# Spreads of a column over the partitions by a DRAM round trip in place of TensorE, and layer 2's sums on VectorE, in a four-layer graph attention kernel

### What is the reference?

```python
# layers 0 and 3: additive attention; k is a column that has to lie along the free axis
feat_proj = feats @ W + b
q = feat_proj @ q_w + q_b            # one number a node
k = feat_proj @ k_w + k_b
logits = q + jnp.swapaxes(k, 2, 1)
masked = logits + (1.0 - adj_mat) * -1e9
masked = jnp.where(masked >= 0, masked, 0.01 * masked)
out = softmax(masked) @ feat_proj + feats
# layer 1: one-head attention of width 256, masked, then layer norm
# layer 2: 8 heads of width 32, with a bias for each pair of nodes
a = x @ w_g[:D]
c = x @ w_g[D:]
scores = Q K^T / sqrt(32) + a[:, :, None] + c[:, None, :] + b_g + log(adjacency + 1e-9)
out = softmax(scores) V + x
```

### Which lines change?

Nineteen of the 24 whole-pair spreads leave TensorE. SyncE stores the column of the pair, 256 numbers that lie one to a partition and graph, to a row of DRAM, waits for it, and loads the row broadcast to all 128 partitions (1 KB each) into a new two-slot buffer, from which VectorE reads. From pair 4 on the exponentials of layer 2 give no row sum; VectorE reduces the exponentials instead, in one instruction for a step. Four of the copies of transposed probabilities of pairs 7 and 8 move from ScalarE to VectorE. The orders of all five engines, the order of all loads and the table of banks are new.

```diff
+BY_DMA = {"kb0": (2, 3, 4, 5, 6, 7), "cb2": (0, 1, 2, 3, 4, 5, 6), "kb3": (0, 1, 2, 3, 4, 5)}
+SUMMED = 4
...
+    "kb0": 2, "cb2": 2, "kb3": 2,
...
 SYNC_ORDER = """
-adj:0 table:0 w0:0 adj:1 xt:1 xt:2 wk1:0 w2q:0 x:0 x:1 adj:2 wq1:0 xt:3 w1c:0 xt:4 adj:3 x:2 rows2:0 w2k:0 xt:5
-rows1:0 w3:0 x:3 w2v:0 xt:6 x:4 adj:4 x:5 x:6 adj:5 y:0 xt:7 y:1 adj:6 x:7 y:2 adj:7 y:3 y:4 y:5 y:6 y:7 y:8
+table:0 w0:0 xt:1 wq1:0 adj:0 adj:1 wk1:0 w3:0 xt:2 x:0 x:1 w2v:0 w1c:0 w2k:0 rows1:0 rows2:0 xt:3 st_kb0:2 adj:2
+adj:3 ld_kb0:2 xt:4 w2q:0 x:2 st_kb0:3 xt:5 xt:6 x:3 ld_kb0:3 x:4 st_cb2:0 st_kb0:4 ld_cb2:0 st_cb2:1 ld_cb2:1 adj:4
+st_cb2:2 ld_kb0:4 ld_cb2:2 st_kb0:5 st_kb3:0 ld_kb3:0 st_cb2:3 ld_cb2:3 x:5 adj:5 st_kb3:1 x:6 ld_kb3:1 y:0 ld_kb0:5
+xt:7 adj:6 st_kb0:6 st_kb3:2 y:1 ld_kb3:2 ld_kb0:6 st_kb0:7 ld_kb0:7 st_kb3:3 st_cb2:4 ld_kb3:3 y:2 adj:7 ld_cb2:4 x:7
+st_cb2:5 ld_cb2:5 st_cb2:6 y:3 ld_cb2:6 st_kb3:4 ld_kb3:4 st_kb3:5 ld_kb3:5 y:4 y:5 y:6 y:7 y:8
```

The end of TensorE's order:

```diff
-qt2:6 ot2:4 kt2:6 v2:6 pt2_3:5 pt2_0:5 xt3:4 cb2:6 sc:6 pt2_1:5 xt2:7 p3:4 pt2_2:5 pv3:3 kt2:7 kb3:4 pv2:5 v2:7 qt2:7
-cb2:7 pt2_0:6 pt2_1:6 pt2_3:6 ot2:5 pt2_2:6 sc:7 pt3:4 xt3:5 pv2:6 pt2_2:7 pv3:4 p3:5 kb3:5 ot2:6 pt2_0:7 pt2_3:7
-pt2_1:7 pv2:7 pt2_2:8 pt2_0:8 pt3:5 xt3:6 pt2_1:8 ot2:7 pt2_3:8 pv3:5 pv2:8 p3:6 ot2:8 xt3:7 kb3:6 xt3:8 p3:7 p3:8
...
+pv3:3 xt2:6 pv2:4 pv1:7 ot2:4 v2:6 pt2_2:5 qt2:6 pt2_0:5 xt3:4 pt2_3:5 pt2_1:5 kt2:6 p3:4 xt2:7 sc:6 pv2:5 v2:7 ot2:5
+kt2:7 qt2:7 cb2:7 xt3:5 pt2_0:6 sc:7 p3:5 pt2_1:6 pt2_2:6 pt3:4 pt2_3:6 pv3:4 pt2_3:7 pv2:6 pt2_3:8 pt2_1:7 ot2:6
+pt2_0:7 pt2_2:7 pt2_2:8 pt2_0:8 pv2:7 pt2_1:8 xt3:6 pt3:5 pv2:8 pv3:5 ot2:7 ot2:8 p3:6 kb3:6 xt3:7 xt3:8 p3:7 p3:8
 pt3:6 kb3:7 kb3:8 pv3:6 pt3:7 pt3:8 pv3:7 pv3:8
 """
```

The end of VectorE's order:

```diff
+rinv3:4 sm2_1:6 sc1:7 sm2_3:6 y:4 p3c:5 rinv2:6 sc1:8 pt2_1c:7 o2:6 z3:5 pt2_0c:7 max3:5 pt2_0c:8 sm2_1:7 sm2_0:7
+pt2_1c:8 sm2_3:7 sm2_3:8 sm2_2:7 sm2_0:8 rinv3:5 lo3:6 rinv2:7 y:5 sm2_1:8 o2:7 sm2_2:8 qk3:6 rinv2:8 o2:8 z3:6 lo3:7
+max3:6 lo3:8 qk3:7 p3c:6 qk3:8 z3:7 z3:8 max3:7 max3:8 rinv3:6 p3c:7 p3c:8 rinv3:7 y:6 rinv3:8 y:7 y:8
 """
 
```

The spreads by DMA:

```diff
+def place_of(name, pair):
+
+    return pair - sum(p < pair for p in BY_DMA.get(name, ()))
...
+        spread_sb = {n: ring(f"spread_{n}", n, [G, P]) for n in BY_DMA}
+        columns_dram = {n: nc.dram_tensor(f"columns_{n}", [pairs, G * P], F32).ap() for n in BY_DMA}
...
+        def moves_before(name, pair):
+
+            return 2 * sum(p < pair and (pair - p) % RINGS[name] == 0 for p in BY_DMA[name])
+
+        def spread_of(name, pair, g):
+
+            if pair in BY_DMA[name]:
+                return at(spread_sb[name], pair)[:, g, :]
+            return bank_of(name, pair)[:, g * P:(g + 1) * P]
+
+        def spread_done(eng, name, pair):
+
+            if pair in BY_DMA[name]:
+                eng.wait_ge(spread[name][pair % RINGS[name]], 16 * (moves_before(name, pair) + 2))
+            else:
+                eng.wait_ge(made[name], place_of(name, pair) + 1)
 
...
+            def store_columns(name, src, src_done):
+
+                def emit(pair):
+                    ready(sp, src_done, pair)
+                    sp.dma_start(columns_dram[name][pair].rearrange("(g p) -> p g", p=P), at(src, pair)[:, :, 1], allow_slow_non_contiguous=True)\
+                      .then_inc(spread[name][pair % RINGS[name]], 16)
+                return emit
+
+            def load_spread(name):
+
+                def emit(pair):
+                    sp.wait_ge(spread[name][pair % RINGS[name]], 16 * (moves_before(name, pair) + 1))
+                    read_out(sp, drained[name], pair, name)
+                    sp.dma_start(flat(at(spread_sb[name], pair)), columns_dram[name][pair:pair + 1, :].broadcast_to([P, G * P]))\
+                      .then_inc(spread[name][pair % RINGS[name]], 16)
+                return emit
+
```

In ScalarE's `exponentials2`:

```diff
+                            sums = {} if pair >= SUMMED else {"accum_out": at(rsum2, pair)[:, g, h:h + 1]}
                             last = act.activation(at(te2, pair)[:, j, c, g, :], at(te2, pair)[:, j, c, g, :], ACT.Exp, scale=-1.0,
-                                                  bias=at(nmax2, pair)[:, j, c, g:g + 1],
-                                                  accum_out=at(rsum2, pair)[:, g, h:h + 1])
+                                                  bias=at(nmax2, pair)[:, j, c, g:g + 1], **sums)
```

In VectorE's `masked_logits`:

```diff
-                    ready(dve, made[f"kb{n}"], pair)
+                    spread_done(dve, f"kb{n}", pair)
...
-                                                        in0=bank_of(f"kb{n}", pair)[:, g * P:(g + 1) * P],
+                                                        in0=spread_of(f"kb{n}", pair, g),
```

In VectorE's `pair_biases2`:

```diff
-                ready(dve, made["cb2"], pair)
+                spread_done(dve, "cb2", pair)
...
-                                                    in0=bank_of("cb2", pair)[:, g * P:(g + 1) * P],
+                                                    in0=spread_of("cb2", pair, g),
```

New steps of VectorE, and what waits for them:

```diff
+            def head_sums2(j):
+
+                def emit(pair):
+                    ready(dve, exp2_done[j], pair)
+                    read_out(dve, s["rinv2"], pair, "small")
+                    gs = span(3, pair)
+                    dve.tensor_reduce(at(rsum2, pair)[:, gs, j::QUADS], at(te2, pair)[:, j, :, gs].rearrange("p c g n -> p g c n"),
+                                      AX_X, ALU.add).then_inc(s["sums2"], 1)
+                return emit
+
+            def copy_probs2(j):
+                def emit(pair):
+                    dve.wait_ge(drained[f"pt2_{j}"], pair)
+                    ready(dve, made[f"pt2_{j}"], pair)
+                    read_out(dve, made["pv2"], pair, "ptm2")
+                    dve.tensor_copy(at(ptm2, pair)[:, j, :, span(3, pair)],
+                                   bank_of(f"pt2_{j}", pair).rearrange("p (c g n) -> p c g n", c=C, g=G)[:, :, span(3, pair)])\
+                       .then_inc(drained[f"pt2_{j}"], 1)
+                return emit
+
             def inverse_sum2(pair):
-                for done in exp2_done:
-                    ready(dve, done, pair)
+                if pair >= SUMMED:
+                    dve.wait_ge(s["sums2"], max(sum_steps[f"sm2_{j}", pair] for j in range(QUADS)))
+                else:
+                    for done in exp2_done:
+                        ready(dve, done, pair)
                 read_out(dve, drained["ot2"], pair, "small")
                 gs = span(3, pair)
```

More of the change, by code:

```diff
@@ L71 @@
+xt:7 adj:6 st_kb0:6 st_kb3:2 y:1 ld_kb3:2 ld_kb0:6 st_kb0:7 ld_kb0:7 st_kb3:3 st_cb2:4 ld_kb3:3 y:2 adj:7 ld_cb2:4 x:7
+st_cb2:5 ld_cb2:5 st_cb2:6 y:3 ld_cb2:6 st_kb3:4 ld_kb3:4 st_kb3:5 ld_kb3:5 y:4 y:5 y:6 y:7 y:8
 """
 TENSOR_ORDER = """
-warm:0 sp0:0 cst:0 p0:0 p0b:0 sr0:0 kb0:0 p0:1 cst1:0 kb0:1 pt0:0 p0:2 pv0:0 comb:0 kb0:2 pt0:1 xt1:0 p0:3 pv0:1 tt1:0
-xt1:1 xc1:0 kb0:3 s1:0 tt1:1 pt0:2 sp3:0 pt1:0 xc1:1 pv1:0 s1:1 pt0:3 pv0:2 p0:4 pt1:1 xt1:2 pv0:3 pv1:1 tt1:2 xt2:0
-xc1:2 s1:2 qt2:0 kt2:0 xt1:3 v2:0 pt1:2 cb2:0 sc:0 xt2:1 tt1:3 xc1:3 pv1:2 qt2:1 pt2_2:0 kt2:1 pt2_3:0 v2:1 s1:3
@@ L77 @@
[L77 to L81, removed]
@@ L82 @@
-xt1:7 kt2:5 pv1:6 v2:5 tt1:7 xc1:7 qt2:5 pt2_3:4 s1:7 pt2_1:4 pt2_2:4 cb2:5 sc:5 pt1:7 xt2:6 pt2_0:4 pt3:3 pv1:7 pv2:4
-qt2:6 ot2:4 kt2:6 v2:6 pt2_3:5 pt2_0:5 xt3:4 cb2:6 sc:6 pt2_1:5 xt2:7 p3:4 pt2_2:5 pv3:3 kt2:7 kb3:4 pv2:5 v2:7 qt2:7
-cb2:7 pt2_0:6 pt2_1:6 pt2_3:6 ot2:5 pt2_2:6 sc:7 pt3:4 xt3:5 pv2:6 pt2_2:7 pv3:4 p3:5 kb3:5 ot2:6 pt2_0:7 pt2_3:7
-pt2_1:7 pv2:7 pt2_2:8 pt2_0:8 pt3:5 xt3:6 pt2_1:8 ot2:7 pt2_3:8 pv3:5 pv2:8 p3:6 ot2:8 xt3:7 kb3:6 xt3:8 p3:7 p3:8
+warm:0 sp0:0 p0:0 cst:0 p0b:0 sr0:0 kb0:0 p0:1 comb:0 pt0:0 kb0:1 sp3:0 pv0:0 p0:2 pt0:1 xt1:0 cst1:0 pv0:1 tt1:0
@@ new lines @@
+xc1:0 s1:0 xt1:1 p0:3 pt1:0 tt1:1 pv1:0 pt0:2 xc1:1 pv0:2 s1:1 xt1:2 p0:4 tt1:2 pt1:1 xt2:0 xc1:2 pv1:1 v2:0 pt0:3
+s1:2 qt2:0 pv0:3 kt2:0 xt1:3 pt1:2 xt2:1 sc:0 pv1:2 tt1:3 v2:1 xc1:3 kt2:1 s1:3 pt2_2:0 qt2:1 pt2_1:0 pt2_3:0 pt2_0:0
+sc:1 p0:5 pt1:3 xt2:2 pv2:0 pt2_2:1 pv1:3 ot2:0 v2:2 qt2:2 xt3:0 pt2_3:1 kt2:2 pt2_1:1 pt2_0:1 p3:0 sc:2 xt2:3 pv2:1
+ot2:1 v2:3 kt2:3 pt2_1:2 xt3:1 pt2_2:2 qt2:3 pt3:0 p3:1 pt0:4 pv3:0 pv0:4 pt2_3:2 pt2_0:2 xt1:4 sc:3 pv2:2 tt1:4 ot2:2
+xc1:4 s1:4 xt3:2 p0:6 pt3:1 pt0:5 p3:2 pt1:4 pv0:5 pv3:1 pt2_0:3 xt1:5 pv1:4 pt2_2:3 pt2_1:3 tt1:5 pt2_3:3 xc1:5 pv2:3
@@ new lines @@
+s1:5 ot2:3 pt3:2 pt0:6 p0:7 pt1:5 pv0:6 xt3:3 pv1:5 xt2:4 xt1:6 p3:3 v2:4 pv3:2 qt2:4 xc1:6 tt1:6 kt2:4 xt2:5 s1:6
+sc:4 pt0:7 qt2:5 pv0:7 pt1:6 v2:5 xt1:7 pt3:3 pv1:6 kt2:5 tt1:7 xc1:7 pt2_1:4 s1:7 sc:5 pt2_3:4 pt2_2:4 pt1:7 pt2_0:4
+pv3:3 xt2:6 pv2:4 pv1:7 ot2:4 v2:6 pt2_2:5 qt2:6 pt2_0:5 xt3:4 pt2_3:5 pt2_1:5 kt2:6 p3:4 xt2:7 sc:6 pv2:5 v2:7 ot2:5
+kt2:7 qt2:7 cb2:7 xt3:5 pt2_0:6 sc:7 p3:5 pt2_1:6 pt2_2:6 pt3:4 pt2_3:6 pv3:4 pt2_3:7 pv2:6 pt2_3:8 pt2_1:7 ot2:6
+pt2_0:7 pt2_2:7 pt2_2:8 pt2_0:8 pv2:7 pt2_1:8 xt3:6 pt3:5 pv2:8 pv3:5 ot2:7 ot2:8 p3:6 kb3:6 xt3:7 xt3:8 p3:7 p3:8
@@ L89 @@
 SCALAR_ORDER = """
[L90 to L103, removed]
```

(57 more changed lines are left out.)

5 lines of the change are left out of this document (3 added, 2 removed), and 61 rows, old and new, of tables (BANKS, SEMAPHORES).

### What does the profiler show before the change?

One profiled execution on the slowest core, in us unless ns is written; L12 is line 12 of the kernel. 1 busy time (PEld: TensorE's weight loads), 2 busy tenths in 40 slices (PEclk: granted clock), 3 DMA queues, 4 the chain that ended last, 5 costly groups with the idle time before them and its releaser, 6 DMA issues.

```text
span 193.3 us, 5701 instructions; the slowest of 8 cores (190.4 to 193.3 us)
## 1 busy us (share of the span) xinstructions
PE 182.0 (94%) x1746; PEld 167.4 (87%) x1746; DVE 146.7 (76%) x651; ACT 145.6 (75%) x526; POOL 78.9 (41%) x90
## 2 busy tenths in 40 slices
...
GB/s 132 205 230 191 169 337 62 3 0 0 70 73 3 29 0 5 0 63 49 5 111 30 0 0 87 0 0 5 0 5 0 3 2 59 0 54 4 56 2 109
DMA packets 10333, 10.40 MB, mean 54 GB/s; under 512 B 704, under 2 KB 9024, under 8 KB 10304
## 3 DMA queue, kind: packets, MB, share of 16 engines
q1 hardware_dynamic: 10160, 9.78, 19.8%
...
## 4 chain that ended last, share of the span: by engine, by line
PE 71%; issue 11%; DVE 5%; ACT 4%; DMA 3%; POOL 3%; POOLq 1%; SPq 0%; DVEq 0%; ACTq 0%
PE ps L491 32%; PE ps L573 7%; PE ps L608 6%; PE ps L504 5%; PE ps L597 5%; PE ps L483 3%; DMA w<-in_fc_w_t 3%; PE ps L623 3%; ACT te_sb L785 2%; PE ps L553 2%; PE ps L563 2%; PE ps L584 2%; PE ps L634 1%; DVE y L1033 1%; PE ps L458 1%
## 5 line engine op out<-in xcount | busy, mean ns | idle before, releaser
L785 ACT ACTIVATE te_sb<-te_sb,nmax 128x128 f32<-128x128 f32 x128 | 49.7, 397 | 0.6 <-DVE nmax L1086 0.6
L1086 DVE CUSTOM_DVE_ANT_0 te_sb<-ps,pair_bias_sb 128x128 f32<-128x128 f32 x128 | 28.7, 286 | 1.9 <-PE ps L597 1.8
L1237 POOL TENSOR_TENSOR x<-o_sb,x 128x512 f32<-128x512 f32 (+1 forms) x9 | 10.7, 1184 | 37.9 <-DVE o_sb L1118 37.9
L785 ACT ACTIVATION_READ_ACCUMULATOR te_sb<-te_sb,nmax 128x1 f32 x128 | 25.1, 196 | 0.0
L730 ACT ACTIVATE e_sb<-leaky_sb,nmax 128x128 f32<-128x128 f32 x48 | 18.9, 398 | 7.4 <-DVE nmax L990 6.0
L918 DVE TENSOR_TENSOR xlo<-ps,xhi 128x512 fp32r<-128x512 f32 (+1 forms) x25 | 16.6, 667 | 8.0 <-ACT xhi L716 8.0
L608 PE MATMUL ps<-table,te_sb 128*128 128x128 f32 x128 | 18.9, 274 | 0.0
L764 ACT ACTIVATE ptm_sb<-ps 128x512 f32<-128x512 f32 (+1 forms) x36 | 18.0, 548 | 0.8 <-PE ps L608 0.7
L716 ACT ACTIVATE xhi<-ps 128x512 fp32r<-128x512 f32 (+1 forms) x25 | 14.3, 580 | 4.5 <-PE ps L504 4.3
L573 PE MATMUL ps<-fp_sb,pt_sb 128*128 128x256 f32 x64 | 16.5, 383 | 0.2 <-ACT pt_sb L740 0.2
L504 PE MATMUL ps<-table,x 128*128 128x128 f32 x96 | 15.0, 277 | 1.2 <-POOL x L1237 1.1
(11 more groups left out here) (134 smaller groups left out, 544.8 us busy)
## 6 DMA issues: line engine op xcount, KB each, us to landing
x<-in_x SPq DMA_DIRECT2D x8, 256.0 KB, 6.1
xt<-in_x_turned SPq DMA_DIRECT2D x7, 256.0 KB, 7.3
out<-y SPq DMA_DIRECT2D x7, 256.0 KB, 2.2
...
rows<-in_later_rows SPq DMA_DIRECT2D x2, 256.0 KB, 8.3
xt<-in_x_turned ACTq DMA_DIRECT2D x1, 256.0 KB, 3.1
w<-in_fc_w_t SPq DMA_DIRECT2D x1, 256.0 KB, 6.1
te_sb<-in_Wk_t SPq DMA_DIRECT2D x1, 256.0 KB, 8.4
```

The lines of the kernel that those rows point to most:

```text
L785: last = act.activation(at(te2, pair)[:, j, c, g, :], at(te2, pair)[:, j, c, g, :], ACT.Exp, scale=-1.0, bias=at(nmax2, pair)[:, j, c, g:g ...
L1086: last = dve.tensor_tensor_reduce(at(te2, pair)[:, j, c, g, :], bank_of(f"sc{j}", whole(pair))[:, (c * G + g) * P:(c * G + g + 1) * P], at ...
L1237: pool.tensor_tensor(at(x3, pair)[:, gs], at(o2, pair)[:, gs], at(x2, pair)[:, gs], ALU.add)\
```

### How fast was the old version?

| | us |
|---|---|
| time before, median of 3 runs | 194.94 (193.94 to 195.33) |
| time of the profiled execution | 195.06 |
| its span, slowest core (of 190.4 to 193.3) | 193.3 |
| PE / DVE / ACT / POOL busy | 182.0 / 146.7 / 145.6 / 78.9 |
| PE busy, 20 to 170 us, sum of the windows | 148.5 |
| ACT busy, 140 to 180 us, sum of the windows | 39.7 |
| DVE busy, 140 to 170 us, sum of the windows | 23.7 |
| DVE L943, 128x512 with PSUM input, mean of one | 0.655 |
| ACT L764, three 128x256 copies in a row at 175.15 us | 0.91 |
| DMA engines' mean busy share, 0 to 20 us and 20 to 40 us | 0.80 and 0.47 |

### Did it help?

New time over old: 2.3985, so slower.

The changed kernel takes 468.05 us (median of 4 runs, 465.78 to 471.21) against 195.13 us for the kernel before on the same chips: 2.3985 times as long, 95% interval 2.376 to 2.4209. The forecast was 190.0 us, range 186.0 to 195.5.

A forecast was written before the change was run, and what follows sets the result against it. TensorE was taken as the bound, busy 148.5 of 150 us from 20 to 170 us, with ScalarE as full from 140 to 180 us. 194.9 - 3.7 - 1.5 + 0.5 = 190.2, stated as 190.0 us, range 186.0 to 195.5.

The forecast's parts named there:

- the price of a round trip through DRAM: Spread's store and load on one queue: estimated 5 us or more, mostly fitting the new orders; 0.5 us added for late spreads.
- The strongest way to the other side: Each of 19 round trips 0.5 us late, 9.5 us against 5.2 gained, about 199 us; slower by over 1%: chance 0.13.
- TensorE is freed of 4.2 us: Nineteen spreads gone at 0.22 us each, nearly all in stretches TensorE fills; 3.7 us of gain taken.
- the sums and copies: ScalarE saves 1.4 us or more on sums and 1.2 us on four copies; busier VectorE eats part, 1.5 us taken.
- 0.29 us for an exponential without its sum: ScalarE's exponential falls from 0.38 to 0.29 us or less; 14 between 168.5 and 175.2 us save 1.4 us or more.
- The twenty reductions: VectorE's added row sums, twelve whole and eight halves, some 10.6 us by the nearest operation on 512 elements.

### Why was the prediction wrong?

**The main cause: neighbouring 4-byte pieces in the store.** The changed kernel took 468.05 us, where 190.0 were forecast. Each of the 19 spreads stores a column of 256 numbers, as 256 pieces of 4 bytes that lie side by side in DRAM. Such a store lands 11.4 us after its issue on the slowest core (median of the ones that the trace has; 8.5 to 18.7), and SyncE waits for it before it issues the load, for 234.6 us in all. With the same 256 pieces 64 bytes apart, and everything else left alone but the address that the load reads, the store landed in 2.5 us and the kernel took 204.2 us. With a store of 1 KB from one partition it took 205.5 us. With no stores and loads at all, and a constant tile in place of these spreads, it took 196.7 us. Measured alone, the store took 11.5 us side by side and 1.6 us with 64 bytes between the starts of the pieces. Why neighbouring pieces are slow is not shown; that their distance decides is.

**The step that failed: the price of a round trip through DRAM.** The prediction took "5 us or more" for a store and a load, from a y store of 256 KB that lands in 2.2 us and an x load, held that the new orders leave room for it, and put 0.5 us into its sum for all late spreads together. But the y store is made of pieces of 1 KB, and the store of a column has another shape, which the `allow_slow_non_contiguous` of the change showed plainly. In the changed kernel the store alone landed in 11.4 us and the load behind it in 16.0 us (medians), and the 19 round trips cost 271 us (468.05 - 196.7) in place of 0.5. The term was too small even where the store is quick: with a store of 1 KB from one partition the round trips still cost 205.47 - 196.74 = 8.7 us, and with the pieces 64 bytes apart 7.5 us, one run each. So the kernel would have missed the forecast's upper bound, 195.5 us, with a quick store too.

The strongest way to the other side, 0.5 us late for each trip and 199 us in the end, had the right mechanism, late round trips on one queue. Its 9.5 us for all trips is about what the quick stores cost, and it was about 29 times too small for the real one: (468.05 - 194.9) / 19 is 14.4 us a trip.

The Trainium skill, page "DMA: Bandwidth & Descriptors", section "Rules for kernel authors", says that a strided last dimension becomes one descriptor for each element. The trace agrees: a spread has 288 packets under 512 B, where it had 17 with the store of 1 KB from one partition. The Trainium skill, page "DMA: Bandwidth & Descriptors", section "Specifications", says that transfers below 512 B fall short of line rate because the DMA engines then do a read-modify-write. Here the measurement is finer: 256 pieces of 4 bytes, all far below 512 B, took 1.6 us when they were 64 B apart, and 128 x 1 KB took 1.7 us, so the small write alone is not the cost.

**Right in count only: TensorE is freed of 4.2 us.** The 38 transposes did go (1746 matmuls to 1708). That TensorE, full before, would turn them into 3.7 us did not hold. With the stores and loads left out the kernel took 196.7 us and not less than 194.5: TensorE was busy for 182.5 us in all, where it had been 182.0, it was idle 3.2 us between 20 and 170 us, where it had been 1.5, and it had 147 instructions left at 170 us, where it had had 129.

**Half right: the sums and copies.** The prediction gave this 1.5 us: 2.6 us saved on ScalarE, of which a busier VectorE eats a part. The size of 0.29 us for an exponential without its sum was right (its saving on 14 of them is 14 x 0.09 = 1.3 us, not the 1.4 of the prediction). The twenty reductions kept VectorE busy for 10.9 us, against the 10.6 us forecast. With the stores and loads left out, putting the sums back on ScalarE took the kernel from 196.7 to 200.8 us, so moving them is worth about 4 us in these orders, more than forecast. The four copies were not tested by themselves; they took 1.7 us of VectorE, which the forecast left out.

**What ate those gains is not settled.** With the stores and loads left out the kernel comes out 1.1% slower than before, although the change takes work off both full engines. It isn't the moved sums: with these on ScalarE again it took 200.8 us, 6.4 more than the kernel before. What is left are the new orders and banks, the four copies and the place from which VectorE reads the spread. VectorE is the candidate, with 58.0 of 60 us from 120 to 180 us, where it had 45.9. Part of its load was not in the forecast. The masked logits read the spread from SBUF and no longer from PSUM, and took 582 ns on average instead of 345; the pair bias 506 instead of 341. That is 24 x 0.237 + 14 x 0.165 = 8.0 us. But the one run that took load off VectorE, by giving the sums back, handed it to ScalarE, and became slower; no run gave VectorE less work without giving another engine more, nor the old orders the new sums.
